# The tail per batch, in buffers of its own and merged with the local layers, and 24 filler products on TensorE

**Trace summary.** The page is one execution under the profiler, slowest core; times in us unless marked ns, Lnnn a source line. Parts: engine busy times, 40 slices in busy tenths (PEclk is TensorE's granted clock), DMA queues, the critical chain, the costliest instruction groups (busy, mean ns, idle before and its releaser), DMA issues.

```text
span 226.4 us, 4211 instructions; the slowest of 8 cores (217.5 to 226.4 us)
## 1 busy us (share of the span) xinstructions
PE 195.2 (86%) x1452; PEld 124.7 (55%) x1452; DVE 147.5 (65%) x429; ACT 124.1 (55%) x289; POOL 47.0 (21%) x53
## 2 busy tenths in 40 slices
PE   6899999596997979999976778699996899998952
PEld 2545556264765666765543554576583454573642
DVE  2794557976286656886877455344566349989973
ACT  3257133434378548567258839655486454983370
POOL 2046400212133100034425211350000000034300
PEclk9999679955579999999999999699999699999988
DMA  6942799420000000113310200000000000000001
GB/s 135 279 191 91 155 301 329 149 49 0 6 0 0 4 0 0 74 45 119 94 71 26 46 3 3 0 3 1 3 1 0 0 0 0 3 0 1 1 3 46
DMA packets 5157, 12.63 MB, mean 56 GB/s; under 512 B 880, under 2 KB 1424, under 8 KB 4880
## 3 DMA queue, kind: packets, MB, share of 16 engines
q1 hardware_dynamic: 5136, 12.36, 18.0%
HBM read 6.82 MB, written 0.26 MB: 31 GB/s over the span
## 4 chain that ended last, share of the span: by engine, by line
PE 53%; DVE 29%; issue 7%; ACT 4%; DMA 4%; SPq 1%; DVEq 1%; POOL 1%; ACTq 0%
PE bank L480 6%; DVE MS L1281 5%; PE quad L622 4%; PE bank L541 4%; PE bank L568 3%; DVE heads L1571 3%; PE bank L465 3%; DMA MS<-tables 3%; PE bank L498 3%; PE bank L659 2%; DVE sines L1248 2%; DVE QK L1247 2%; PE bank L422 2%; PE quad L644 2%; DVE Q L1507 2%
## 5 line engine op out<-in xcount | busy, mean ns | idle before, releaser
L1621 POOL TENSOR_TENSOR QK<-QK,swapped 128x512 f32<-128x512 f32 x16 | 20.2, 1267 | 66.3 <-DMA swapped<-sines 66.3
L986 ACT ACTIVATE MS<-MS,fnm 128x128 f32<-128x128 f32 x64 | 24.9, 389 | 14.7 <-DVE fnm L1289 13.9
L1647 POOL TENSOR_TENSOR MS<-MS,frs 128x512 f32<-128x512 f32 x16 | 16.6, 1039 | 45.4 <-DVE frs L1292 45.4
L1281 DVE CUSTOM_DVE_ANT_0 MS<-bank,W,qn 128x128 f32<-128x128 f32 x64 | 18.6, 348 | 10.3 <-PE bank L480 8.5
L1378 DVE TENSOR_REDUCE nmax<-quad 128x4 f32<-128x1024 f32 x16 | 18.8, 1218 | 1.7 <-PE quad L622 1.5
L948 ACT ACTIVATE squares<-bank 128x512 f32<-128x512 f32 x16 | 9.6, 598 | 17.8 <-DVE sines L1248 17.8
L1059 ACT ACTIVATE PT<-quad 128x1024 f32<-128x1024 f32 x16 | 15.4, 1017 | 4.7 <-PE quad L644 4.0
L480 PE MATMUL bank<-QK 64*64 64x64 f32 (+2 forms) x256 | 15.8, 301 | 1.9 <-DVEq L1288 1.0
L498 PE MATMUL bank<-W,MS 128*128 128x128 f32 x64 | 11.9, 316 | 6.0 <-DVEq L1288 5.7
L1247 DVE TENSOR_TENSOR QK<-bank,rope 128x512 f32<-128x512 f32 x16 | 11.0, 688 | 8.2 <-PE bank L423 7.4
L480 PEld LDWEIGHTS bank<-QK 64*64 64x64 f32 (+1 forms) x256 | 11.5, 167 | 7.4 <-issue 5.0
(11 more groups left out here) (215 smaller groups left out, 417.5 us busy)
## 6 DMA issues: line engine op xcount, KB each, us to landing
swapped<-sines SPq DMA_DIRECT2D x32, 128.0 KB, 2.1
W<-w SPq DMA_DIRECT2D x1, 1562.0 KB, 16.8
W<-w SPq DMA_DIRECT2D x1, 1561.5 KB, 12.2
V<-V SPq DMA_DIRECT2D x8, 128.0 KB, 2.4
W<-w SPq DMA_DIRECT2D x1, 793.5 KB, 7.0
W<-w SPq DMA_DIRECT2D x1, 594.5 KB, 10.2
W<-w SPq DMA_DIRECT2D x1, 544.0 KB, 9.1
W<-w SPq DMA_DIRECT2D x2, 256.0 KB, 6.1
```

The lines of the kernel that those rows point to most:

```text
L986: m = A(P, P, ACT.Exp, bias=pair_rows(fnm, b, s)[:, i:i + 1], accum_out=pair_rows(fsum, b, s)[:, i:i + 1])
L1281: dve.tensor_tensor_reduce(pair(MS, b, s)[:, c], t[:, a:a + 128], wt("band")[:, i % 2 * 128:i % 2 * 128 + 128], qn[:, 2 * b + i % 2, h:h + ...
L1621: gp.tensor_tensor(QK[:, p, :, tokens(b)], QK[:, p, :, tokens(b)], swapped[:, b, k % NSIN, :, :], ALU.add)\
L1647: gp.tensor_tensor(P, P, pair_rows(frs, b, s - 1).unsqueeze(2).to_broadcast([128, 4, 128]), ALU.mult)\
```

**Old kernel.**

- time, median of 3 runs: 228.24 us (228.09 to 228.99)
- the profiled execution: 228.27 us, span 226.4 us (core 1)
- spans of cores 0 to 7: 226.3, 226.4, 217.5, 224.9, 224.8, 225.3, 224.7, 225.2 us
- mean granted TensorE clock, cores 0 to 7: 0.915, 0.915, 0.963, 0.922, 0.922, 0.911, 0.930, 0.922
- busy on core 1: PE 195.2 us (86%), DVE 147.5 (65%), ACT 124.1 (55%), POOL 47.0 (21%)
- chain that ended last, by engine: PE 53%, DVE 29%, issue 7%, ACT 4%, DMA 4%

**Computes.**

```python
def reference(...):                  # x: (16, 256, 128), f32
    h = layernorm(x)
    a = _L0_attn_ref(h, ...)         # latent attention, 16 heads of 8, then @ Wo + bo
    f = _L0_ffn_ref(h, ...)          # 2 layers: local attention (8 heads of 64, window 64),
                                     # then layernorm, w1, a * gelu(g), w2
    x = x + a * silu(f)
    c = layernorm(x)
    m = c + _mamba2(c, ...)          # in_proj, conv of 4 taps, softplus(dt), state scan,
                                     # * silu(z), rms norm, out_proj
    # gate: softmax over the top 2 of 8 logits, from the mean of c over the sequence
    e = sum(gate[k] * gelu(c @ expert_w[k].T + expert_b[k]) for k in range(8))
    return x + m * silu(e)
```

**Modification.** The tail is written per batch: a step takes one batch (256 columns), and an expert step makes the products of two experts of one batch in one bank. All its buffers are cut per batch from those that the same batch's local layers have left, so that a batch's tail doesn't touch what the other batch still uses. The two tails are streams 2 and 3 of MERGE. In the new order the first tail step of batch 0 stands behind the last f_mlp step of batch 1 and ahead of its f_end and c_ln. From then on the tails of batch 0 and batch 1 alternate. The order of the local and attention steps is new as well. The operations of VectorE and ScalarE on [128, batch, ...] operands become one for each batch, those of `softplus` (15 steps on 128x16 before, 128x8 for each batch now) among them; the scans of c_decay and the mixing of experts were per batch before. The attention's output product moves from the quad PSUM tensor to a bank for each batch.

Stream w is new: 24 filler products of 256 columns each, written to the bank that PE fills next, which nobody reads (weights times weights). 21 of them stand among the local layers and the attention, 2 at the start of the tail of batch 0, 1 ahead of the last steps. The 3 products after the last c_ln step are gone; those of the start stay.

```diff
 C_STEPS = [
-    ("c_dt", 0), ("c_expert", 0), ("c_expert", 1), ("c_dt", 1), ("c_conv", 0), ("c_conv", 1), ("c_conv_bc",),
...
+    [("c_dt", 0, 0), ("c_conv", 0), ("c_z", 0), ("c_conv_bc", 0), ("c_decay", 0, 0), ("c_rows", 0), ("c_dt", 0, 1),
...
+    [("c_dt", 1, 0), ("c_conv", 1), ("c_dt", 1, 1), ("c_conv_bc", 1), ("c_z", 1), ("c_decay", 1, 0),
...
 ]
+NWARM = 24
 MERGE = (
-    "110a01a10a10a110a10a1a01a1010a101a010a110001010a11a0110a0110a10a011010101a010a01010a1010a0a0a0a10a0a"
-    "0110c101"
+    "wa110011wwwwwa00aaw01a00a1101010www0110100a01ww0w10awa10101a00a10a1w0110a001a10ww01w010a01a0awc011a0"
+    "1ww1a01aa101a101a10a010w01a221222w11222323322223323232223323223333223333223323332322322333233332w233"
 )
-ORDER = [("first_x",)] + side_by_side(_0=local_steps(0), _1=local_steps(1), _a=A_STEPS, _c=[("c_weights",)])
-ORDER += C_STEPS
+ORDER = [("first_x",)] + side_by_side(_0=local_steps(0), _1=local_steps(1), _2=C_STEPS[0], _3=C_STEPS[1], _a=A_STEPS,
+                                      _c=[("c_weights",)],
+                                      _w=[("warm", i) for i in range(NWARM)])
...
-        eg = [half[:, a * TOK:a * TOK + TOK] for half in (ms, roped) for a in range(NE // 2)]
+        eg = [[t[:, 6 * SEQ + e * SEQ:6 * SEQ + e * SEQ + SEQ] for t in (QK_b[b], squares_b[b]) for e in range(2)]
+              + [V_b[b][:, e * SEQ:e * SEQ + SEQ] for e in range(4)] for b in range(NB)]
...
+        def next_bank():
+
+            n = len(work_place)
+            return WORK[n % NBANK], (work_read[n % NBANK], n // NBANK)
...
+            def warm_step(i):
+
+                t, free = next_bank()
+                pe.wait_ge(weights("fqk0_0"), 16)
+                pe.wait_ge(*free)
+                mm(t[:, 0:SEQ], wt("fqk0_0")[:, 0:128], wt("fqk0_0"), start=True, stop=True)
...
             def c_ln(b, part):
...
-                if b == 1:
-                    pe.wait_ge(weights("inp"), 16)
-                    warm(3, WARM)
...
-            def c_expert(e):
-
-                pe.wait_ge(*bank_free(("expert", e)))
-                t, full = bank_to_fill(("expert", e))
-                mm(rows2(t[:, :]), wt("ew")[:, e * D:e * D + D], cxn, start=True, stop=True).then_inc(full, 1)
+            def c_expert(b, n):
+
+                pe.wait_ge(S["c_xn", b], 2)
+                pe.wait_ge(*bank_free(("expert", b, n)))
+                t, full = bank_to_fill(("expert", b, n))
+                for i in range(2):
+                    e = 2 * n + i
+                    m = mm(t[:, i * SEQ:i * SEQ + SEQ], wt("ew")[:, e * D:e * D + D], cxn[:, b, :], start=True,
+                           stop=True)
+                m.then_inc(full, 1)
...
+            def f_end(b):
+
+                pe.wait_ge(S["a_oT"], b + 1)
+                pe.wait_ge(*bank_free(("a_wo", b)))
+                t, full = bank_to_fill(("a_wo", b))
+                mm(t[:, 0:SEQ], wt("wo"), aoT[:, tokens(b)], start=True, stop=True).then_inc(full, 1)
...
                 elif k < 4 + len(SERIES):
-                    m = STT(out=dt_p, in0=dt_p, scalar=SERIES[k - 4], in1=dt_w2, op0=ALU.add, op1=ALU.mult)
+                    m = STT(out=dt_p[b], in0=dt_p[b], scalar=SERIES[k - 4], in1=dt_w2[b], op0=ALU.add, op1=ALU.mult)
```

More of the change, by code:

```diff
@@ L111 @@
     "x_loaded x_stats x_mv x_log x_rstd x_rows_n first_low first_high xn x_kept a_q_filled a_q "
[L112 to L115, removed]
+    "a_k_filled a_k latent a_v max_filled neg_max m_rows exp_filled a_exp a_heads a_rsum a_norm a_oT "
+    "out_stored conv_weights "
 ).split()
@@ L287, in build, with per_batch @@
[L287 to L290, removed]
+        def per_batch(t, pattern):
+            return [t[:, b].rearrange(pattern) for b in range(NB)]
+        QK_b = per_batch(QK, "p f i t -> p (f i t)")
+        squares_b = per_batch(squares, "p f i t -> p (f i t)")
+        sines_b = per_batch(sines, "p n i t -> p (n i t)")
@@ new lines, in build @@
+        swapped_b = per_batch(swapped, "p n i t -> p (n i t)")
+        V_b = [V[:, 2 * b:2 * b + 2, :].rearrange("p t d -> p (t d)") for b in range(NB)]
+        MS_b = [MS[:, 6 * b:6 * b + 6, :].rearrange("p n s -> p (n s)") for b in range(NB)]
+        PP_b = [PP_[:, 4 * SW * b:4 * SW * b + 4 * SW] for b in range(NB)]
+        cs = [t.rearrange("p (j t) -> p j t", j=XBC) for t in sines_b]
+        zs = [t[:, 0:2 * SEQ].rearrange("p (j t) -> p j t", j=2) for t in swapped_b]
+        xd = [t[:, 2 * SEQ:].rearrange("p (t h d) -> p t h d", t=2, h=MH) for t in swapped_b]
@@ new lines, in build @@
+        out_scaled = [t[:, 896:1152].rearrange("p (t d) -> p t d", t=2) for t in MS_b]
+        out_rows = [t[:, 1152:1408].rearrange("p (t d) -> p t d", t=2) for t in MS_b]
+        poolb = [t[:, 1408:1536] for t in MS_b]
+        ym = [t[:, 0:2 * SEQ].rearrange("p (j t) -> p j t", j=2) for t in PP_b]
+        ysq = [t[:, 2 * SEQ:].rearrange("p (j t) -> p j t", j=2) for t in PP_b]
+        dt_raw, dt_e, dt_w, dt_w2, dt_p, dt_pos, dt_, dt_dA = ([dt7[:, k, 2 * b:2 * b + 2, :] for b in range(NB)]
+                                                               for k in range(8))
@@ L347, in run, with weights_by, weights_done @@
                     steps[name](*args)
[L349 to L354, removed]
+        def weights_by(h):
+            return "weights_dve" if h in (0, 2) else "weights_pool"
+        def weights_done(h, by):
+            return sum(weights_by(i) == by for i in range(h + 1))
         def rows2(t):
@@ L479, in each @@
                         lo = 64 * i
-                        m = mm(t[rows, j * SW:j * SW + SW][:, into], QK[lo:lo + 64, 2 * g + j, 0, tokens(b)][:, q],
-                               QK[lo:lo + 64, 2 * g + j, 1, tokens(b)][:, k], start=True, stop=True)
+                        m = mm(t[rows, j * SW:j * SW + SW][:, into], QK[lo:lo + 64, b, 2 * g + j, 0, q],
+                               QK[lo:lo + 64, b, 2 * g + j, 1, k], start=True, stop=True)
                         if j == 1 and rows.start == 64:
@@ L682, in a_exp, with a_out @@
                     m.then_inc(full, 1)
[L684 to L696, removed]
+            def a_out(b):
+                pe.wait_ge(S["a_norm"], PLANES * (b + 1))
+                pe.wait_ge(*bank_free(("a_oT", b)))
+                t, full = bank_to_fill(("a_oT", b))
+                for j in range(2):
+                    m = pe.transpose(t[:, j * 128:j * 128 + 128], AN[:, 2 * b + j, :, :].rearrange("p h d -> p (h d)"),
+                                     ident)
+                m.then_inc(full, 1)
[4 more added lines that the diff above has]
+                mm(t[:, 0:SEQ], wt("wo"), aoT[:, tokens(b)], start=True, stop=True).then_inc(full, 1)
             def c_weights():
@@ L751, in c_conv_bc @@
[L751 to L757, removed]
-                        m = mm(rows2(t[:, :]), conv_w[:, j - XCONV, k, :], cxp[:, :, k:k + SEQ], start=(k == 0),
-                               stop=(k == TAPS - 1))
-                    m.then_inc(full, 1)
@@ L790, in c_decay, with c_conv @@
-            def c_decay(k):
-                if k == 0:
-                    pe.wait_ge(S["dA"], 1)
-                pe.wait_ge(*bank_free(("m_dA", k)))
-                t, full = bank_to_fill(("m_dA", k))
+                pe.wait_ge(S["pooled", b], 2)
+                pe.wait_ge(*bank_free(("logits", b)))
+                t, full = bank_to_fill(("logits", b))
+                mm(t[:, 0:NE], poolb[b], wt("gw"), start=True, stop=True).then_inc(full, 1)
+            def c_conv(b):
+                pe.wait_ge(S["c_xn", b], 2)
+                pe.wait_ge(*bank_free(("m_x", b)))
+                t, full = bank_to_fill(("m_x", b))
+                for c in range(XCONV):
+                    m = mm(t[:, c * SEQ:c * SEQ + SEQ], inp[:, DI + c * 128:DI + c * 128 + 128], cxn[:, b, :],
+                           start=True, stop=True)
+                m.then_inc(full, 1)
@@ new lines, in c_conv_bc @@
+            def c_conv_bc(b):
+                pe.wait_ge(S["c_xn", b], 2)
+                pe.wait_ge(S["conv_weights"], XBC - XCONV)
+                pe.wait_ge(*bank_free(("m_bc", b)))
+                t, full = bank_to_fill(("m_bc", b))
+                for j in range(XBC - XCONV):
+                    for k in range(TAPS):
+                        m = mm(t[:, j * SEQ:j * SEQ + SEQ], conv_w[:, j, k, :], cxp[:, b, k:k + SEQ], start=(k == 0),
+                               stop=(k == TAPS - 1))
+                m.then_inc(full, 1)
@@ new lines, in c_z, with c_rows @@
+            def c_z(b):
+                pe.wait_ge(S["c_xn", b], 2)
+                pe.wait_ge(*bank_free(("m_z", b)))
+                t, full = bank_to_fill(("m_z", b))
+                for j in range(2):
+                    m = mm(t[:, j * SEQ:j * SEQ + SEQ], inp[:, j * 128:j * 128 + 128], cxn[:, b, :], start=True,
+                           stop=True)
+                m.then_inc(full, 1)
+            def c_rows(b):
+                pe.wait_ge(S["conv_silu", b], 3)
```

(166 more changed lines are left out.)

458 lines of the change are left out of this document (161 added, 297 removed).

**Predicted.** The prediction took PE, with its clock, to bound the local layers and DVE the tail. Its terms summed as 228.2 - 9 + 4 - 4 - 5 + 3 = 217.2, stated as 217.5 us, 8 times in 10 between 209 and 225.

**Outcome.** New time over old: 0.9884, so faster.

The changed kernel takes 225.72 us against 228.17 us for the kernel before in the same call (ratio 0.9884, 95% interval 0.986 to 0.9908). It is faster by 1.2%, where 4.7% was forecast, and 225.72 lies just above the range of 209 to 225. The profiled execution took 225.59 us, its slowest core, core 2, 223.3 us. In some executions a few cores run at a much lower clock (about 0.8) than the others; there the time is left out and only the other cores are read.

A forecast was written before the change was run, and what follows sets the result against it.

The forecast's parts named there:

- The clock in the local layers: Local layers, 46 to 64 us: fillers keep PE's clock up, most cores come near core 2, -9 us; fillers cost +4 us.
- The three products of 512 columns that the change drops: Tail: the 3 filler products stand on the chain, so dropping them gives -4.0 us.
- Merging the tail of batch 0 with the last local steps of batch 1: Ahead of the tail, 164 to 178 us: batch 0's tail fills waits of DVE and PE, -5 us.
- More and smaller operations: Tail: about 15 more softplus operations of 0.19 us and more fixed costs of halved operations, +3 us.
- The way to slower that the prediction named: Whole kernel: clock falls elsewhere, 10.9 us of fillers on PE's path, tail gains only its lost fillers; about 235 us.

**Why the prediction was wrong.**

The forecast was 217.5 us, 10.7 us below the 228.2 us of before; the measured time is 225.7 us. Two steps failed: the gain of the clock in the local layers was put far too high, and the gain from dropping three products of 512 columns wasn't there at all. The direction was right in part by luck, since most of what the fillers give the slowest core comes at a place that the forecast didn't name. The steps one by one:

**The clock in the local layers: -9 us for the clock and +4 us for the fillers, together -5 us. Mis-sized; -2.0 us came.** The step took the fastest core of before (217.5 us at a clock of 0.963) for what most cores would reach, and counted its whole lead of 8.9 us, of which 7.4 had come by the last local product. The 24 filler products did raise the clock, from 0.911-0.930 on seven cores to 0.942-0.956 on all eight, and between 46 and 64 us from 0.50 to 0.81 on the slowest core (0.50 to 0.59 in the changed kernel without them). But PE spends most of what it gains on the fillers themselves: in the first 170 us of the slowest core it is busy for 155.4 us and was for 149.4. The last product of the local layers starts at 170.6 us on the slowest core and not at 172.6, and on that fastest core it had started at 165.2. Only 0.7 of these 2.0 us go when the fillers are taken out again; the rest came with the new order of the steps. With 21 of the fillers put alone into the kernel before, the clock rose on its best core to 0.983, and still its last local product started at 167.6 us, later than the 165.2 of before, and the whole kernel took 230.3 to 232.3 us. A filler takes about 0.45 us at the full clock, and where it doesn't lie in a wait it costs that, in a part that PE bounds.

**The three products of 512 columns that the change drops: -4.0 us. Wrong in its mechanism.** They stood on the chain with 4.03 us, so the step took them for a cost. Taken out of the kernel before alone, they give nothing: the tail (what lies behind the start of the last local product) takes 53.4 us on average for 53.5, and 231.2 us in all in the one timing. Without them PE reaches the next products, those of the first experts, only 2.2 us earlier, since the rest of the 4.03 us lay in a wait that stays; then its clock is down to 1.2 GHz for part of them, and they take 2.56 us for 1.82. The three products were covering a wait and paying for the clock of the work behind them.

**Merging the tail of batch 0 with the last local steps of batch 1: -5 us. Right in sign, and somewhat larger.** With the first five tail steps of batch 0 put behind the last local steps of batch 1, the kernel took 232.4 us, 6.7 us more. But the gain is not only what the step named, waits filled with work. It is PE's clock as well: unmerged, the clock's mean over the tail was 0.78 to 0.87, and merged 0.92. Between cores with the same mean clock some 4 us are left for the merging itself (an estimate).

**More and smaller operations: +3 us. Right as far as the runs show.** VectorE is busy for 42.2 us in the tail and was for 39.2, which is the forecast's 3 us of busy time; what they cost in time was not measured by itself. Each softplus operation costs 0.16 us on 128x8 and 0.17 us on 128x16, so that one per batch nearly doubles the cost. Such operations count in full in this tail: with 12 of them left out the kernel took 222.4 us, 3.3 us less. The Trainium skill, page "VectorE: DVE Perf Modes", section "The TRN2 errata — SBUF-src ops pay a fixed extra latency per instruction", says that VectorE pays a fixed extra latency for each instruction on SBUF operands, and not one in proportion to their size; the trace agrees (halving the operand took 7% off).

**Left out: ScalarE's tables.** With two batches at different places of the tail, the functions change more often in the chain. Four loads of 1.28 us stand in the chain of the tail, where there was none before, a cost that the forecast put at nothing. But replacing every Silu and Gelu of the tail by a function that needs no load gave only 1.9 us.

The tail as a whole was to lose 6 us (-4 - 5 + 3) and lost 1.1 us, from 53.8 to 52.7 us. The missing 4.9 us are near what the dropped products fell short of (nearly all of the 4.0 us) and what the tables cost (1.9 us), less what merging gave beyond its 5 us. But the experiments change one thing each, at different places and partly in the other kernel, so their prices needn't add up, and I don't divide it further.

**The main cause of the measured outcome.** The 1.2% come from the clock that the fillers hold up. Without the 24 fillers, and with all else of the change, the kernel took 229.5 us in one timing, as much as the kernel before, and in six executions the slowest core of a die (cores 0 to 3 or 4 to 7) took 226.1 us on average, against 222.5 with the fillers and 226.5 before. (Over all cores, and not only the slowest, the fillers give 2.2 of the 3.0 us that the change brings.) On the slowest core the gain that they bring isn't where I looked for it: the last local product starts 0.7 us earlier with them, while the tail is 3.1 us shorter (52.7 us against 55.8), at a clock of 0.92 against 0.81. In that tail PE has two waits of 0.84 and 1.39 us close together, between 178 and 182 us. Without the fillers the clock fell from 2.4 to 1.2 GHz about there on five of six cores, for a longer or shorter stretch, and while it was down a product of 256 columns took 1.22 us for 0.61; the tails of these cores took 53.2 to 55.8 us. The sixth core had the same waits, kept the full clock, and took 52.7 us, as every core does with the fillers, one of which stands in this very place. So the lower clock, and not some other effect of the fillers, is what makes the tail longer; why it fell on some cores and not on one is open. The Trainium skill, page "TensorE: Matmul & The Clock Gate", section "Part 1: The HAM clock gate (the "warmup" mystery)", says that the clock of the array is 1.2 or 2.4 GHz by how busy PE has been of late; the trace agrees on the two levels (1.22 us against 0.61), while the same waits led to either of them. Which of the 24 carry the gain was read from these timelines; a kernel with the fillers of the tail alone, or of the local layers alone, wasn't tried.

The way to slower that the prediction named (about 235 us, the clock falling elsewhere and the fillers on PE's path) came true by its second half in the order of the kernel before: there the clock rose, and the fillers still cost some 2 us more than it gave back.

**What to carry to other kernels.**

Before you count filler products on the critical chain as a gain when they go, look at the clock behind them: price them together with the work that they keep at 2.4 GHz (here 4.03 us of fillers gave nothing measurable when they went). Place fillers by the waits, at the last short waits ahead of a stretch that PE bounds (a reading of these traces; no run has such fillers alone); in a stretch that PE fills anyway they cost their own time. Read every core before you take the fastest for what a change can reach: the same kernel gave 217.5 and 226.4 us on two cores of one execution. When a stage is split per batch, count the small operations of its busiest engine first, since each comes twice at nearly its full cost.

**What was not expected of the hardware.**

The clock fell after short waits with work between them: 0.84 and 1.39 us with 1.13 us of products between in the changed kernel without fillers, and 1.84 us ahead of products that already ran at 1.2 GHz on core 5 of the unmerged kernel. And the same waits didn't always bring it down: core 0 of the former went through its waits at the full clock, and core 3 of the latter ran the products behind its wait of 1.85 us at the full clock (0.70 us).

VectorE's product of 128x384 takes 0.55 us alone and 1.34 us while GpSimd makes a product of the same shape. The timeline of the changed kernel, core 2, all engines, and then of VectorE alone later:

```profile
196.42 1.00 POOL L1652 TENSOR_TENSOR squares<-QK,MS 128x384 f32<-128x384 f32 x1 [10.10 <-DVE QK L1549]
...
196.50 1.34 DVE L1559 TENSOR_TENSOR squares<-QK,MS 128x384 f32<-128x384 f32 x1 [0.22 <-DVE QK L1549]
```

```profile
207.71 0.55 DVE L1559 TENSOR_TENSOR squares<-QK,MS 128x384 f32<-128x384 f32 x1
```

GpSimd's own starts first, at 196.42 us, and takes 1.00 us; VectorE's ends 0.42 us behind it. The Trainium skill, page "SBUF — State Buffer", section "SBUF: two separate sides", says that the two engines share a pair of ports that one of them holds for a whole instruction; the trace agrees. Handing GpSimd half of such products isn't free for VectorE, which bounds this tail.
